# Expert FFN tiles with the hidden layer produced transposed, and stack loads spread over six chunks

### What is the reference?

```python
def _L0_ffn_ref(x, W1, W2, Wg, bg):          # W1 (8,128,512), W2 (8,512,128)
    logits = xf @ Wg + bg
    one_hot = jax.nn.one_hot(jnp.argmax(logits, axis=-1), e, dtype=x.dtype)
    h = jax.nn.gelu(jnp.einsum('td,edh->eth', xf, W1), approximate=True)
    y = jnp.einsum('eth,ehd->etd', h, W2)
    out = jnp.einsum('etd,te->td', y, one_hot)
...
def _L0_attn_b_ref(x, Wq, Wk, Wv, Wo, bo, w, v):
    q, k, val = (proj(Wq), proj(Wk), proj(Wv))      # 16 heads of 8
    scores = jax.nn.relu(jnp.einsum('bhqd,bhkd->bhqk', q, k)) * R_hat[None]
...
x = x + block_a(layernorm(x)); x = x + ffn(layernorm(x))
x = x + attn_b(layernorm(x));  x = x + ffn(layernorm(x))
```

### Which lines change?

In the expert stages W1's slice becomes the stationary operand and the transposed tokens the moving one, in four matmuls of 128 columns each, whose outputs are the hidden layer already transposed. VectorE reads the tile's expert number into a register (one read per tile) and copies that expert's 128 x 512 slice of W1 into a fixed, doubled buffer, from which TensorE loads it. `turn_hidden`, its banks and VectorE's copy of its result are gone; the gelu writes `hidT` directly; `down` and the output copy follow two tiles behind `turn_x` instead of three. GpSimd's store now also waits for a semaphore of the slot numbers' copy. In `project` the six pairs of stack loads are issued one pair after each of the chunks 1 to 6, instead of all after chunk 1.

```diff
+            firsts = SLOT_TILES - FOUR + 1
+            for n in range(FOUR - 2, -1, -1):
+                word = tilee[:, FOUR - 1:] if n == FOUR - 2 else words[n % 2][:, :]
+                to = const["four_experts"] if n == 0 else words[(n + 1) % 2]
...
+        up_w = [stack.enter_context(nc.sbuf_tensor(tag + f"up_w{u}", [P, HID], FP32)) for u in range(2)]
...
-        FIRST = U + 3
+        LAST = 2
+        FIRST = U + LAST
...
-                    act.wait_ge(hidT_psum, j - 1)
-                nc.scalar.activation(hid[:, u % 2, :], hid_bank[u % 2][:, :], ACT.Gelu_apprx_tanh).then_inc(hid_sbuf, 1)
+                    act.wait_ge(y_psum, j - 1)
+                nc.scalar.activation(hidT[:, u % 2, :], hid_bank[u % 2][:, :], ACT.Gelu_apprx_tanh).then_inc(hid_sbuf, 1)
...
-            in_steps(nc.scalar, ((gelu, 1), (copy_y, 3)))
+            in_steps(nc.scalar, ((gelu, 1), (copy_y, 2)))
...
+                pool.wait_ge(number_ready, i * U + (u + 1))
...
-                nc.vector.tensor_copy(number[:, u:u + 1], xt[:, u, C:ROW])
-
-            def copy_hidden(j, u, turn):
-                dve.wait_ge(hidT_psum, j + 1)
+                nc.vector.tensor_copy(number[:, u:u + 1], xt[:, u, C:ROW]).then_inc(number_ready, 1)
+
+            def copy_up_w(j, u, turn):
+                e = nc.vector.value_load(const["tile_expert"][0:1, bass.ds(j, 1)], min_val=0, max_val=NE - 1)
                 if later(j, 2):
-                    dve.wait_ge(y_psum, j - 1)
-                nc.vector.tensor_copy(hidT[:, u % 2, :], hidT_bank[u % 2][:, :]).then_inc(hidT_sbuf, 1)
-
-            in_steps(nc.vector, ((copy_number, 1), (copy_x, 0), (copy_hidden, 2)))
+                    dve.wait_ge(hid_psum, j - 1)
+                nc.vector.tensor_copy(up_w[u % 2][:, :], w["w1"][:, bass.ds(e * HID, HID)]).then_inc(up_ready, 1)
+
+            in_steps(nc.vector, ((copy_up_w, 0), (copy_number, 1), (copy_x, 0)))
...
             def up(j, u, turn):
-                e = expert(j, 2 + (u - (FIRST - 1)) % U)
+                pe.wait_ge(up_ready, j + 1)
                 pe.wait_ge(xT_sbuf, j + 1)
                 if later(j, 2):
                     pe.wait_ge(hid_sbuf, j - 1)
-                nc.tensor.matmul(hid_bank[u % 2][:, :], xT[:, u % 2, :], w["w1"][:, bass.ds(e * HID, HID)],
-                                 start=True, stop=True).then_inc(hid_psum, 1)
-
-            def turn_hidden(j, u, turn):
+                for k in range(NHC):
+                    last = nc.tensor.matmul(hid_bank[u % 2][:, k * P:(k + 1) * P], up_w[u % 2][:, k * P:(k + 1) * P],
+                                            xT[:, u % 2, :], start=True, stop=True)
+                last.then_inc(hid_psum, 1)
+
+            def down(j, u, turn):
+                e = expert(j, (u - (FIRST - LAST)) % U)
                 pe.wait_ge(hid_sbuf, j + 1)
-                if later(j, 2):
-                    pe.wait_ge(hidT_sbuf, j - 1)
-                for k in range(NHC):
-                    last = nc.tensor.transpose(hidT_bank[u % 2][:, k * P:(k + 1) * P],
-                                               hid[:, u % 2, k * P:(k + 1) * P], const["ident"][:, :])
-                last.then_inc(hidT_psum, 1)
-
-            def down(j, u, turn):
-                e = expert(j, (u - (FIRST - 3)) % U)
-                pe.wait_ge(hidT_sbuf, j + 1)
...
-            in_steps(nc.tensor, ((turn_x, 0), (up, 1), (turn_hidden, 2), (down, 3)), load_experts)
+            in_steps(nc.tensor, ((turn_x, 0), (up, 1), (down, 2)), load_experts)
...
-def load_stack(eng, b, n, qs, ks, stacked, q_dram, k_dram):
+def load_stack(eng, b, n, qs, ks, stacked, q_dram, k_dram, parts=range(PARTS)):
 
 
     wide = NH * SEQ
-    for r in range(PARTS):
+    for r in parts:
...
                         load_values(sp, b, b, places["values"], places["v_flat"], places["values_here"])
-                        load_stack(sp, b, b, places["qs"], places["ks"], places["stacked"], q_dram, k_dram)
+                if 1 <= c <= 2 * PARTS:
+                    b, r = divmod(c - 1, PARTS)
+                    load_stack(sp, b, b, places["qs"], places["ks"], places["stacked"], q_dram, k_dram, [r])
```

More of the change, by code:

```diff
@@ L19 @@
 NHC = HID // P
-SIX = 6
+FOUR = 4
 ROW = C + 1
@@ L419, in route @@
         tilee = stack.enter_context(nc.sbuf_tensor(tag + "tilee", [P, SLOT_TILES], FP32))
-        words = [stack.enter_context(nc.sbuf_tensor(tag + f"words{b}", [P, SLOT_TILES - SIX + 1], FP32)) for b in range(2)]
+        words = [stack.enter_context(nc.sbuf_tensor(tag + f"words{b}", [P, SLOT_TILES - FOUR + 1], FP32)) for b in range(2)]
         pR = stack.enter_context(nc.psum_tensor(tag + "pR", [P, 2, NE * NT], FP32))
@@ L562, in expert_tiles @@
         xT = stack.enter_context(nc.sbuf_tensor(tag + "xT", [P, 2, P], FP32))
-        hid = stack.enter_context(nc.sbuf_tensor(tag + "hid", [P, 2, HID], FP32))
         hidT = stack.enter_context(nc.sbuf_tensor(tag + "hidT", [P, 2, HID], FP32))
@@ L566, in expert_tiles @@
         hid_bank = [stack.enter_context(nc.psum_tensor(tag + f"hid_bank{b}", [P, HID], FP32)) for b in range(2)]
-        hidT_bank = [stack.enter_context(nc.psum_tensor(tag + f"hidT_bank{b}", [P, HID], FP32)) for b in range(2)]
         y_bank = [stack.enter_context(nc.psum_tensor(tag + f"y_bank{b}", [P, 512], FP32)) for b in range(2)]
@@ L574, in expert_tiles @@
         hid_sbuf = stack.enter_context(nc.semaphore(tag + "hid_sbuf"))
-        hidT_psum = stack.enter_context(nc.semaphore(tag + "hidT_psum"))
         passed = stack.enter_context(nc.semaphore(tag + "passed"))
-        hidT_sbuf = stack.enter_context(nc.semaphore(tag + "hidT_sbuf"))
+        up_ready = stack.enter_context(nc.semaphore(tag + "up_ready"))
+        number_ready = stack.enter_context(nc.semaphore(tag + "number_ready"))
         y_psum = stack.enter_context(nc.semaphore(tag + "y_psum"))
@@ L604, in in_steps @@
                         f(i * U + j, j % U, i + j // U)
-            for s in range(FIRST + LOOPED, SLOT_TILES + 3):
+            for s in range(FIRST + LOOPED, SLOT_TILES + LAST):
                 one(s)
@@ L613, in _ @@
         def _(sp):
-            for u in range(U):
-                sp.dma_start(xt[:, u, :], slots_dram[u * P:(u + 1) * P, :]).then_inc(loaded[u], 16)
             def load_next(i, u):
@@ L621, in load_next @@
                 sp.dma_start(xt[:, u, :], slots_dram[bass.ds(i * (U * P) + (U + u) * P, P), :]).then_inc(loaded[u], 16)
+            for u in range(U):
+                sp.dma_start(xt[:, u, :], slots_dram[u * P:(u + 1) * P, :]).then_inc(loaded[u], 16)
             with nc.sync.Fori(0, TURNS - 1) as i:
@@ L690, in load_experts @@
             def load_experts(i):
-                word = nc.tensor.value_load(const["six_experts"][0:1, bass.ds(i * U + (FIRST - 3), 1)],
-                                            min_val=0, max_val=NE ** (U + 2) - 1)
-                for n in range(U + 2):
+                word = nc.tensor.value_load(const["four_experts"][0:1, bass.ds(i * U + (FIRST - LAST), 1)],
+                                            min_val=0, max_val=NE ** U - 1)
+                for n in range(U):
                     experts[n] = (word >> (3 * n)) & (NE - 1)
@@ L1371, in program @@
             slot=sb("slot", [P, NT], U32), tile_expert=sb("tile_expert", [P, SLOT_TILES], I32),
-            six_experts=sb("six_experts", [P, SLOT_TILES - SIX + 1], I32),
+            four_experts=sb("four_experts", [P, SLOT_TILES - FOUR + 1], I32),
             ident16=sb("ident16", [P, P], BF16), after=sb("after", [P, P], BF16),
```

### What does the profiler show before the change?

The page is one execution under the profiler, slowest core; times in us unless marked ns, Lnnn a source line. Parts: engine busy times, 40 slices in busy tenths (PEclk is TensorE's granted clock), DMA queues, the critical chain, the costliest instruction groups (busy, mean ns, idle before and its releaser), DMA issues. The chain is left out here.

```text
span 877.1 us, 16746 instructions
## 1 busy us (share of the span) xinstructions
PE 588.7 (67%) x5014; PEld 439.6 (50%) x5015; DVE 504.9 (58%) x1662; ACT 393.7 (45%) x755; POOL 491.6 (56%) x497
## 2 busy tenths in 40 slices
PE   0297998510089994643499999999997700399990
PEld 0064565300057773321377777777776600277770
DVE  2478886279134442852488888787875740144442
ACT  1467785340033331423378787878784200133330
POOL 3467784237724453442577777778785437245450
PEclk9987676655589998786699999999999855599995
DMA  9960000001011212354332323232300001111116
GB/s 205 163 199 1 1 1 1 0 12 54 30 47 54 60 54 64 91 145 130 96 93 85 98 85 101 86 95 87 97 24 1 1 24 54 39 56 55 54 45 197
DMA packets 65650, 61.16 MB, mean 70 GB/s; under 512 B 6496, under 2 KB 58976, under 8 KB 63312
## 3 DMA queue, kind: packets, MB, share of 16 engines
q1 hardware_dynamic: 52624, 47.21, 21.6%
q0 software_dynamic: 4544, 9.35, 3.1%
q10 hardware_dynamic: 8448, 4.20, 1.7%
HBM read 35.49 MB, written 22.88 MB: 67 GB/s over the span
## 5 line engine op out<-in xcount | busy, mean ns | idle before, releaser
L1200 POOL TENSOR_TENSOR t_weighted<-t_weighted,t_top 128x1024 f32<-128x1024 f32 x96 | 181.1, 1894 | 50.7 <-DVE t_top L1160 35.2
L1222 ACT ACTIVATE t_probs<-t_turned 128x512 f32<-128x512 f32 x192 | 104.5, 602 | 16.9 <-PE t_turned L1101 16.9
L1101 PE MATMUL t_turned<-ident,t_weighted 128*128 128x128 f32 x768 | 100.8, 274 | 0.1
L708 PE MATMUL e_xT_bank<-ident,e_xt 128*128 128x128 f32 x78 | 22.3, 288 | 113.6 <-DMA e_xt<-slots 113.4
L1168 DVE CUSTOM_DVE_ANT_0 t_weighted<-t_score,table 128x256 f32<-128x256 f32 x256 | 93.3, 421 | 2.9 <-PE t_turned L1101 2.9
L533 POOL DMA_INDIRECT slots<-routed,slot x64 | 66.4, 1038 | 46.6 <-DVE slot L487 27.7
L1101 PEld LDWEIGHTS t_turned<-ident,t_weighted 128*128 128x128 f32 x768 | 86.1, 141 | 2.0 <-POOL t_weighted L1200 0.6
L1215 ACT ACTIVATE t_score<-t_score 128x1024 f32<-128x1024 f32 x64 | 65.4, 1022 | 48.0 <-PE t_score L1091 48.0
L715 PE MATMUL e_hid_bank<-w,e_xT 128*128 x156 | 85.6, 632 | 1.4 <-issue 0.9
L653 POOL DMA_INDIRECT expert_out<-e_yt,e_number x78 | 76.7, 984 | 12.2 <-issue 12.2
L733 PE MATMUL e_y_bank<-w,e_hidT 128*128 x624 | 82.7, 275 | 0.3
(11 more groups left out here) (199 smaller groups left out, 1222.2 us busy)
## 6 DMA issues: line engine op xcount, KB each, us to landing
qs<-query_parts SPq DMA_DIRECT2D x48, 192.0 KB
ks<-key_parts SPq DMA_DIRECT2D x48, 192.0 KB
slots<-blank SPq DMA_DIRECT2D x2, 2515.5 KB, 27.8
e_xt<-slots SPq DMA_DIRECT2D x78, 64.5 KB, 1.9
query_parts<-p_split_q SPq DMA_DIRECT2D x16, 192.0 KB, 2.4
key_parts<-p_split_k SPq DMA_DIRECT2D x16, 192.0 KB, 2.6
values<-v_ones SPq DMA_DIRECT2D x16, 144.0 KB, 2.2
x<-in_L_attn_a_x ACTq DMA_DIRECT2D x8, 256.0 KB, 7.8
```

The lines of the kernel that those rows point to most:

```text
L1101: last = nc.tensor.transpose(turned_bank[half][:, j * P:(j + 1) * P], weighted[u % W][:, (half * 4 + j) * P:(half * 4 + j + 1) * P], const ...
L1200: nc.gpsimd.tensor_tensor(view, view, tops[u % W][:, 0:heads].unsqueeze(2).broadcast_to((P, heads, (tile + 1) * P)), ALU.subtract).then_in ...
L1222: nc.scalar.activation(probs[u % 2][:, half * 512:(half + 1) * 512], turned_bank[half][:, :], ACT.Exp).then_inc(exped, 1)
```

### What were the times without the change?

| what | value |
| --- | --- |
| time, median of 3 runs | 881.61 us |
| profiled execution, its time / its span | 879.1 us / 877.1 us |
| mean granted TensorE clock, share of full speed | 0.832 |
| first expert stage, first `turn_x` to last `down` begun | 243.4 to about 339 us |
| second expert stage | 758.7 to about 855 us |
| `project`, first DVE addition to attend's first matmul | about 349 to 426.8 us |
| 280 to 380 us: granted clock, DMA share, GB/s | 0.91, 0.27, 75 |
| 770 to 800 us: PE busy of 30 us, granted clock | 29.76 us, 1.00 |
| 365 to 375 us: DMA share, GB/s | 0.50, 142 |
| 380 to 385 us: DMA share, GB/s | 0.79, 169 |
| 385 to 405 us: busy time of all five engines | 0 us |

### Did it help?

The kernel now needs 5.4% less time.

The new kernel took 833.33 us (median of 4 runs, 831.87 to 837.17) against 882.41 us in the same comparison: ratio 0.9458, 95% interval 0.9421 to 0.9495, 49 us less. The profiled execution of after was the slowest of its four (837.17 us, span 835.1 us) and that of before (879.1 us, span 877.1 us) was faster than all four of its timed runs, so the two traces differ by 42.0 us only.

What follows compares the result with a forecast made beforehand. TensorE was taken to bound the expert stages at full clock. From 881.6 us, 33 us (tiles 31, the rest shorter filling and draining) and 16 us in `project` were subtracted: 832.6, taken as 832 us, range 820 to 847.

Steps and rivals of the forecast that it cites:

- The price of a tile: Expert stages: a tile takes 1.98 us instead of 2.38, without the transposes' 0.44 us; 78 tiles save 31 us.
- One stage less of filling and draining: Expert stages: a pipeline shorter by one stage saves about 1 us in each expert stage.
- VectorE's new work: Expert stages: W1 copy out of SBUF plus register read stay off the path while VectorE's round is below 1.98 us.
- the feared slow case: Expert stages: dear register read makes VectorE's round 2.8 us; 78 tiles cost 33 us more, total 899 us; slower 0.03.
- 16 us of a 24 us stall: In `project`: spread loads overlap the remaining chunks but their work stays, so 16 us of ScalarE's 24 return.
- The reason given for the stall: In `project`: a few DMA engines seem to carry the stack loads, at 102 GB/s and a DMA share of 0.30.

### Why was the prediction right?

Forecast were 832 us (820 to 847) and a faster kernel at 0.95; measured 833.33 us, ratio 0.9458 (0.9421 to 0.9495).

**The main cause** is TensorE's time in the two expert stages. Before, it was busy 94.70 of 95.83 us in the first and 94.84 of 95.59 us in the second, and with W1 as the stationary operand the hidden layer comes out transposed, so the four transposes per tile fall away. Tiles of 2.38 us became tiles of 1.98 us; 78 tiles and the edges gave 15.8 + 15.0 = 30.8 us between the traces, and TensorE's busy time in them fell by 30.7 us. With the expert stages changed alone the kernel took 850.6 us against 881.16. With four transposes per tile, whose result nobody uses or waits for, added to the new kernel, it went back to 867.25 us. The rest came from `project`: with only the loads spread the kernel took 867.79 us.

**The price of a tile** was forecast as 2.38 + 0.04 - 0.44 = 1.98 us from the distances between TensorE's instructions, with `up` in its new form priced like `down`. It was 1.98 us. The subtraction holds because the small gaps stayed: 34 tiles took 80.78 us for undisturbed passes of 2.30 us, and take 67.18 us for passes of 1.90 us, 2.6 us over in both. That they would stay was not argued; four transposes added for nobody filled them, and cost 0.35 us a tile instead of 0.44. Starts have to be used, not durations: the last matmul of a group overlaps the next group by about 0.16 us. The new `up` held the engine for 0.89 us, as against 0.90 forecast.

**One stage less of filling and draining** was put at 1 us per expert stage, 2 us together. This term was too large, and its mechanism hardly exists here: while the pipeline fills and drains, TensorE works on almost without a wait, so there is little idle time that a shorter pipeline could spare. From the first `turn_x` to the end of the last `down` it stood idle 1.13 and 0.75 us before, 0.39 and 0.27 us after, 1.2 us less in both stages together; and from there to the end of the two intervals passed 1.2 us more. The expert intervals shrank by 30.8 us, and 78 x 0.40 = 31.2 us are already the tiles' part. The slow start costs both kernels nearly the same: both stages begin at a granted clock of 0.50 (1.2 GHz), the mean over each whole stretch was 0.97 before and after, and the first two `up` groups of the first stage take 2.05 us and 1.91 us, against 2.07 and 1.81 us before.

**VectorE's new work was forecast to stay off the path.** Right, and tested: with every W1 slice copied twice the tile stayed at 1.99 us, and the expert stages were 0.1 and 0.5 us longer. The copy out of SBUF took 0.43 us where the one out of PSUM of the same size took 0.69 us; the forecast had left this saving out of its sum, rightly, since it is off the path. The Trainium skill (VectorE: DVE Perf Modes, Mode 2×_2P) says that an fp32 copy with both sides in SBUF can use both read ports and PSUM has one; the two durations agree in direction. The register read that each copy needs never showed: before its copies VectorE waited 0.71 us for TensorE to release the buffer, and in program order the read stands ahead of that wait. So the feared slow case (a VectorE round of 2.8 us) was far off.

**`project` was forecast to give back 16 us of a 24 us stall**, because the loads' work stays although it overlaps. It gave 14.2 us between the traces and 13 us alone (867.79 us). ScalarE's wait of 24.2 us became three of 8.2 us together, 16 us less. Then the end of the stage lost some again: GpSimd's idle time before `attend` grew from 4.1 to 10.2 us, since the second stack's loads, issued after chunks 4 to 6, stand ahead of the last stores. With these loads behind the stores this idle time was 5.8 us and the stage 2.9 us shorter, at 55.21 us.

**The reason given for the stall was weak.** The forecast read the DMA share of 0.30 at 102 GB/s as a few engines carrying the loads, and in part of the stall the share was indeed 0.19, that of three in sixteen. But with each q load cut into three plain ones, in the old burst, the share rose to 0.70 and the rate only to 132 GB/s; the wait fell from 24.2 to 22.0 us and the kernel took 877.19 us, 4 us less. The gain of the change comes from the order: a store needed for a buffer's release no longer stands behind twelve loads. SyncE took 15.28 us to issue one pair of stores behind the burst, and at most 2.27 us with the loads spread; loads and stores together moved 204 GB/s in 31 us, against 140 GB/s in the 31 us around the old stall. What limits a burst of such loads was not found.

**That the total came within 1.3 us is partly luck.** The two parts, measured in the traces, give 30.8 + 14.2 = 45 us, and in kernels with one part alone 31 + 13 = 44 us; the forecast had 33 + 16 = 49. The medians moved by 49 us, but stretches that no change touches differ by several us from one execution to the next: the one ahead of the first expert tile took 239.04 to 246.99 us in eight traces.

### What carries over to other kernels?

Where TensorE has no gap, a transpose of a product's result is paid (taking four away saved 0.40 us a tile here, adding four cost 0.35); look whether exchanging the stationary and the moving operand gives the result transposed already, and let an engine with room prepare the operand that would need a register per tile. Price such a change by the distance between the starts of groups of the same form. When one long wait hangs on a store, look what was issued ahead of it in the same queue: interleaving the transfers that nobody needs yet recovers the wait, less what they still delay at the stage's end.

### What was not expected of the hardware?

- Cutting the burst's six broadcast loads into eighteen plain ones raised the mean busy share of the DMA engines from 0.32 to 0.70 and the rate only from 103 to 132 GB/s. A high DMA share is not a high rate.
- GpSimd's indirect DMA went from 0.98 us with a gap of 0.16 us before it to 1.08 us with a gap of about 0.45 us. The 34 that began during VectorE's copy of W1 took 1.18 to 1.22 us, the 44 others 0.98 to 1.05 us; in the kernel before, whose copies of this size read PSUM, all 78 took 0.98 to 0.99 us. With a second copy per tile the mean stayed at 1.07 us, but the second of the two copies took 0.46 us on average instead of 0.43. The gap of 0.45 us also shows after VectorE's last copy, so the copy is not its cause; this stays open. None of it was on the path.
- `project` with the loads spread took 58.07, 58.56, 59.17 and 62.07 us in four traces with the same code in that stage, `attend` 331.86 to 336.07 us over all eight traces, and the stretch ahead of the first expert tile, which no kernel here changes, 239.04 to 246.99 us; so a total that differs by 5 us does not show by itself a change in one stage.
